# Moving the gate's modulation row out of the stage boundaries of a two-layer conditioned transformer

**Profile.** How to read it: one execution, slowest core, us unless ns; L and a number is a source line. 1 busy time by engine, 2 the same in 40 slices (tenths; PEclk the granted TensorE clock), 3 DMA queues, 4 the chain that set the end, 5 groups by cost and what they waited for, 6 DMA issues and landing times.

```text
span 486.0 us, 6147 instructions; the slowest of 8 cores (481.1 to 486.0 us)
## 1 busy us (share of the span) xinstructions
PE 448.1 (92%) x2261; PEld 296.9 (61%) x2261; DVE 278.7 (57%) x355; ACT 199.5 (41%) x326; POOL 123.4 (25%) x124
## 2 busy tenths in 40 slices
PE   1779999999998999999989898899999799999996
PEld 0557664333475888888758764343337478888874
DVE  1467845757565954534446787876646166614225
ACT  1371135567427523322373344554672464102000
POOL 5421005113222500200138699345231100000000
PEclk9979999999998999999999998898999689999999
DMA  7949921536407283142052054276340614300002
GB/s 199 293 148 246 207 70 58 131 87 168 140 15 246 25 305 130 29 162 86 1 194 88 1 131 111 47 192 153 67 151 25 217 43 146 114 1 0 1 0 86
DMA packets 30759, 54.87 MB, mean 113 GB/s; under 512 B 3637, under 2 KB 4917, under 8 KB 30730
## 3 DMA queue, kind: packets, MB, share of 16 engines
q1 hardware_dynamic: 29722, 54.40, 39.5%
q10 hardware_dynamic: 1008, 0.08, 0.1%
HBM read 40.71 MB, written 1.05 MB: 86 GB/s over the span
## 4 chain that ended last, share of the span: by engine, by line
PE 67%; issue 12%; DVE 8%; POOL 3%; DMA 3%; ACT 2%; POOLq 2%; SPq 1%; DVEq 1%; ACTq 0%
PE psum L609 10%; PE psum L610 9%; PE psum L611 9%; PE psum L752 6%; PE psum L742 5%; PE psum L760 5%; PE psum L724 4%; DVE row_max L1075 3%; DMA raw<-in_qk 3%; PE psum L622 3%; PE psum L624 3%; PE psum L623 3%; POOL sinv L1140 2%; PE psum L775 2%; PE psum L776 2%
## 5 line engine op out<-in xcount | busy, mean ns | idle before, releaser
L1075 DVE TENSOR_REDUCE row_max<-psum 128x2 f32<-128x1024 f32 x64 | 75.0, 1216 | 19.5 <-PE psum L724 19.5
L930 ACT ACTIVATE probs<-psum 128x512 f32<-128x512 f32 x128 | 66.1, 605 | 40.1 <-PE psum L742 40.1
L609 PE MATMUL psum<-h_high,w_high 128*128 128x512 f32 (+1 forms) x184 | 74.5, 405 | 5.4 <-DVE h_low L1051 5.3
L610 PE MATMUL psum<-h_low,w_high 128*128 128x512 f32 (+1 forms) x184 | 73.0, 397 | 0.0
L611 PE MATMUL psum<-h_high,w_low 128*128 128x512 f32 (+1 forms) x184 | 72.8, 396 | 0.0
L609 PEld LDWEIGHTS psum<-h_high,w_high 128*128 128x128 f32 (+1 forms) x184 | 35.1, 191 | 16.0 <-issue 7.5
L622 PE MATMUL psum<-stacks,qk 128*128 128x512 f32 (+1 forms) x108 | 42.3, 392 | 0.2 <-DVE stacks L472 0.2
L624 PE MATMUL psum<-stacks,qk 128*128 128x512 f32 (+1 forms) x108 | 42.1, 390 | 0.0
L623 PE MATMUL psum<-stacks,qk 128*128 128x512 f32 (+1 forms) x108 | 42.1, 390 | 0.0
L742 PE MATMUL psum<-stacks 98*128 98x512 f32 x128 | 40.1, 433 | 0.3
L611 PEld LDWEIGHTS psum<-h_high,w_low 128*128 128x128 f32 (+1 forms) x184 | 35.0, 190 | 8.0
(11 more groups left out here) (131 smaller groups left out, 718.3 us busy)
## 6 DMA issues: line engine op xcount, KB each, us to landing
raw<-in_mod SPq DMA_DIRECT2D x12, 1024.0 KB, 5.3
stacks<-qk SPq DMA_DIRECT2D x96, 128.0 KB, 2.5
raw<-in_a SPq DMA_DIRECT2D x6, 1024.0 KB, 8.0
raw<-in_down SPq DMA_DIRECT2D x6, 1024.0 KB, 6.3
raw<-in_qk SPq DMA_DIRECT2D x4, 1024.0 KB, 11.5
raw<-in_v SPq DMA_DIRECT2D x2, 1024.0 KB, 7.6
raw<-in_proj SPq DMA_DIRECT2D x2, 1024.0 KB, 7.8
raw<-in_g SPq DMA_DIRECT2D x2, 1024.0 KB, 5.3
```

The costliest lines, as they stand in the source:

```text
L609: pe.matmul(target, sh, mh, start=(i == 0), stop=False)
L610: pe.matmul(target, sh, ml, start=False, stop=False)
L930: act.activation(probs[:, kt % 2, h, :], bank[b], ACT.Exp, scale=SCALE).then_inc(*exped.post((l, g, kt, h)))
L1075: dve.tensor_reduce(row_max[:, g % 2, heads, qt], psum[:, b:b + 2, :], AX.X, ALU.max).then_inc(*max_read.post((l, g, qt, pair)))
```

**Starting point.**

- time, median of 3 runs: 486.8 us (485.83 to 544.66)
- time of the profiled execution: 487.83 us
- its span on the slowest core (core 3): 486.0 us
- spans of the eight cores: 481.1 to 486.0 us
- mean granted TensorE clock, cores 0 and 3: 0.989 and 0.968
- TensorE matmul busy: 448.1 us (92%)
- VectorE, ScalarE, GpSimd busy: 278.7, 199.5, 123.4 us
- chain that ended last: TensorE, issue, VectorE: 67%, 12%, 8%

**Reference program.**

```python
# layer 0
mod = silu(c) @ w_ada + b_ada
shift_msa, scale_msa, gate_msa, shift_mlp, scale_mlp, gate_mlp = split(mod, 6, axis=1)
h = layer_norm(x) * (1 + scale_msa) + shift_msa
q, k, v = h @ w_qkv
o = softmax(q @ k.T * scale) @ v
x = x + gate_msa * (o @ w_proj + b_proj)
h2 = layer_norm(x) * (1 + scale_mlp) + shift_mlp
x = x + gate_mlp * (gelu(h2 @ w_fc1 + b_fc1) @ w_fc2 + b_fc2)
# layer 1: RMS norms with weights, q and k normed and rotated, and the MLP
x = x + gate_mlp * ((silu(h2 @ w1.T) * (h2 @ w3.T)) @ w2.T)
```

**Patch.** The gate's row is made on TensorE after the last turn, its copy comes after the modulation, and its spreading with the bias addition goes behind the first products of the next stage. In `tail()` of stages 0 and 2 ScalarE's apply of tile 1 now comes ahead of the copy of the shift row, and the statistics of tile 3 ahead of the read of the picked shift. Idle transposes: 4 after the gate row at each boundary, and 4 more ahead of the last turn for stages 0 and 2 (before: 2 and 3 in stage 1, 3 in the others). The gate's spread takes PSUM bank b + 3 in place of b + 1. No work is left out.

```diff
-        outs = [("mod_out", l, shift, b + 3), ("mod_out", l, scale, b), ("mod_out", l, gate_of, b + 1)]
+        outs = [("mod_out", l, shift, b + 3), ("mod_out", l, scale, b)]
         if stage == 1:
 
             s = [product[0], update[0], product[1], stats[0], update[1], product[2], apply[0], stats[1], update[2], turn[0],
                  product[3], apply[1], stats[2], turn[1], rows[0], rows[1], update[3], stats[3], apply[2], copies[0], turn[2],
-                 outs[0], copies[1], rows[2], outs[1], copies[2], ("occupy", 2, b + 2), apply[3], turn[3], outs[2],
-                 ("occupy", 3, b)]
+                 outs[0], copies[1], outs[1], apply[3], turn[3], rows[2], ("occupy", 4, b)]
         else:
-            s = [*product, update[0], stats[0], update[1], stats[1], update[2], apply[0], copies[0], turn[0], rows[0], rows[1],
-                 stats[2], update[3], apply[1], turn[1], outs[0], copies[1], apply[2], stats[3], turn[2], outs[1], rows[2],
-                 copies[2], apply[3], turn[3], outs[2], ("occupy", 3, b + 2)]
-        return s + [("whole", n)] + [("modulate", n, c) for c in range(DC)] + [("gate", l, gate_of)]
+            s = [*product, update[0], stats[0], update[1], stats[1], apply[0], update[2], apply[1], stats[2], turn[0],
+                 rows[0], copies[0], update[3], turn[1], rows[1], apply[2], copies[1], stats[3], outs[0], turn[2],
+                 outs[1], apply[3], ("occupy", 4, b + 2), turn[3], rows[2], ("occupy", 4, b)]
+        return s + entry(n) + [copies[2]], [("mod_out", l, gate_of, b + 3), ("gate", l, gate_of)]
+
+    def entry(n):
+
+        return [("whole", n)] + [("modulate", n, c) for c in range(DC)]
...
-            s += Q(0, 0) + Q(0, 1) + [("rms", 0, 0), ("split", ("v", 1, 0), "parts", "dve")] + Q(0, 2)
+            s += Q(0, 0) + Q(0, 1) + gate_steps + [("rms", 0, 0), ("split", ("v", 1, 0), "parts", "dve")] + Q(0, 2)
...
         for j in range(CHUNKS[l]):
             s += [(up, l, j) for up in ("a", "g")[:l + 1]]
+            if j == 1 - l:
+                s += gate_steps
```

More of the change, by code:

```diff
@@ L160, in schedule @@
           ("split", ("qk", 0, 0), "dve", "dve", "pool"), ("mod_out", 0, SCALE_MSA, 7), ("turn", 0, 3), ("occupy", 13, 4)]
-    s += [("whole", 0)] + [("modulate", 0, c) for c in range(DC)]
+    s += entry(0)
     for l in range(2):
@@ L228, in schedule @@
         s += [("inverse", l, NG - 1), ("scale", l, NG - 1), ("o_split", l, NG - 1)]
-        s += tail(2 * l, [("proj", l, 0, 0, DC - 1), ("proj", l, 1, 0, DC - 1), ("proj", l, 0, DC - 1, DC),
+        t, gate_steps = tail(2 * l, [("proj", l, 0, 0, DC - 1), ("proj", l, 1, 0, DC - 1), ("proj", l, 0, DC - 1, DC),
                           ("proj", l, 1, DC - 1, DC), ("proj", l, 2, 0, DC), ("proj", l, 3, 0, DC)])
+        s += t
         if l == 0:
@@ L250, in schedule @@
         if l == 0:
-            s += tail(1, last)
+            t, gate_steps = tail(1, last)
+            s += t
         else:
```

**Predicted.** Prediction: TensorE, busy 92% of the span, starves at three stage boundaries on a serial chain for the last token tile. Sum: 486.8 - 6.7 + 3.0 = 483.1, so 483.0 us; range 479.5 to 486.2 us.

**After the run.** The kernel needs nearly the same time, 0.21% more.

The changed kernel takes 488.53 us (median of 22 runs) against 487.59 us for the kernel before in the same comparison: a ratio of 1.0021, interval 1.0013 to 1.003. It is slower by about 1 us. A later comparison gave 1.0017 (0.9989 to 1.0044), which alone does not tell the two apart. Some executions of either kernel run with several cores at a lower granted clock and take 15 to 58 us longer, and the ratios leave these out. The profiled execution of the changed kernel took 488.56 us; its slowest core is core 2 with a span of 486.7 us. The page shows work on the engines that has hardly moved.

What follows compares the result with a forecast made beforehand.

Steps and rivals of the forecast that it cites:

- What bounds the boundaries: At three stage boundaries TensorE starves on one serial chain for the last token tile, from update to next stage's first product.
- First boundary, 2.4 us gained: Last tile's statistics ahead of the picked-shift wait, gate copy gone: last turn (transposes) near 146.4 instead of 148.82, 2.4 us gained.
- Second boundary, 1.3 us gained: Gate copy, started at 246.33 after waiting 1.74 us, leaves the last apply's way; scale pick moves up: about 1.3 us gained.
- Third boundary, 3.0 us gained: ScalarE's 3.91 us wait for the gate row goes; turn near 383.4 instead of 386.61, taken as 3.0 us gained.
- The gate's spread among the products, 3.0 us given back: Three spreads of the gate row over all partitions, 1.02 us measured once, now among products keeping TensorE busy: 3.0 us lost.
- 0.5 us for the bank that VectorE must read first: VectorE must read the gate's bank before the fourth hidden chunk may use it: 0.5 us added.
- 0.5 us for a clock that falls less often: Granted clock expected to fall less often: 0.5 us taken off the time.
- The way it could end slower: Gate-bank stalls of 1.5 us per boundary, and half clock stretching gate row and transposes beyond modulation, half the gain lost: 488.5 us.

**Why the prediction was wrong.**

The prediction gave 483.0 us, a gain of 3.8 us, with a range up to 486.2; measured were 488.53 us, a loss of 0.94 us. The step that failed is one that the prediction put at nothing: what the gate's late read does to VectorE's own order. The main cause is the place of one VectorE instruction. The addition that reads the gate row ahead of layer 1's attention stands in front of the first reduction of squares there; it waited 6.01 us for TensorE, while the squares behind it had been ready for 3.00 us, and the chain of squares, inverse roots and rotation reached TensorE 4.3 us late (279.05 instead of 274.73 on core 0). About 3 us of this are the instruction's place; the other 1.2 us go with TensorE's clock behind the boundary. With this one instruction moved behind the second reduction, and nothing else, the kernel took 485.14 us, 3.45 us less than a variant on the same chip that has it in place and only ten more idle transposes (488.59), and the attention stretch went from 130.36 to 125.89 us. With the second boundary alone changed, the same stretch grew from 125.5 to between 129.3 and 130.6 us.

The loss is bound to where it was measured. On the chip where the instruction was moved, the kernel before took 491.47 us instead of 487.6, so there even the variant with the instruction in place was 0.6% faster than it; why the kernel before is slower on that chip stays open.

- **What bounds the boundaries** was right: a serial chain for the last token tile, with TensorE starved behind it.
- **First boundary, 2.4 us gained** was right: 2.2 us. The last turn came 6.61 instead of 8.85 us after the last product.
- **Second boundary, 1.3 us gained** was wrong. The last turn did come 1.65 us earlier, but the first product then followed it 1.39 us later than before, so 0.26 us were gained. The step that failed here is that I followed the transposes only. The modulation also needs the scale, and its scaling on VectorE took 1.33 us instead of 0.24 us, until a fill of 3.51 us on GpSimd ended. With the fill held back the scaling took 0.17 us, and the stretch from last turn to first product 2.62 instead of 3.78 us. In the kernel before the scaling came later against the fill (from 245.32 us, the fill ended at 245.54) and the last turn ended later than both. The Trainium skill, "SBUF — State Buffer", section "SBUF: two separate sides", says that GpSimd and a VectorE instruction in a 2-port mode share a pair of ports, that whichever starts first holds it for its whole instruction, and that the other fully blocks. The two ends, 245.95 and 245.92 us, agree with it; the mode of the scaling is not in the trace.
- **Third boundary, 3.0 us gained** was nearly right: 2.35 us on the median core. The rows behind the 3.0 were of core 3, whose clock was at 0.50 from 383 to 390 us; its last turn came 11.44 us after its last product, against 9.19 on the others, and 6.84 in the changed kernel. So up to 2.25 us of what core 3 gained are the clock's, and not the order's.
- **The gate's spread among the products, 3.0 us given back** was right in size for the two MLPs, which took 0.87 us (layer 1) and 1.46 us (layer 0) more; that this is the spread of about 1 us, in layer 0 with the bank's wait of the next point, is argued from its length and was not tested by an edit. In layer 1's attention it cost nothing that shows: with VectorE's instruction moved, TensorE kept this work and still waited 1.10 us for the rotated queries, and the stretch took 125.89 us, against 125.95 with the spread back in the boundary.
- **0.5 us for the bank that VectorE must read first** named the wrong price of the same instruction. On core 0 TensorE waited 0.25 us for the gate's read, in the first MLP:

```profile
159.01 0.50 PE L616 MATMUL psum<-h_high,w_high 128*128 128x512 f32 x1 [0.25 <-DVE gate L1035]
```

  I looked at whom the addition keeps from a PSUM bank, and not at what stands behind it in VectorE's own order. This is the step that cost the 3.45 us. The Trainium skill, "TensorE: Matmul & The Clock Gate", section "Architectural detail: the array is 16× 32×32, not 1× 128×128", calls ScalarE's and VectorE's queues strictly first in, first out; VectorE's 6.01 us of waiting, with the next instruction's operand there from 254.82 on, agrees.
- **0.5 us for a clock that falls less often** was wrong in sign. In layer 1's attention every core of the kernel before spent 10.2 to 10.4 us at 1.2 GHz, and the changed kernel's cores 13.7 to 19.1 us. Behind the second boundary core 0's granted clock was 0.57 from 249 to 253 us, against 1.00 before, after TensorE had waited 1.72 us for the modulation (1.19 before). Ten more idle transposes brought it back to 1.00 there and the first reduction 1.24 us nearer, but the clock then fell more later on (0.53 from 301 to 312 us), the whole stretch had a mean of 0.93 on core 0 against 0.95 without them, and no time was gained. The cost of this to the whole kernel stays open.
- **The way it could end slower** named 488.5 us, which is what was measured, but by stalls on the gate's bank of 1.5 us at each boundary and a gate row that outlasts the modulation. Neither happened: TensorE waited for that bank once, for 0.25 to 0.28 us on the eight cores, and at all three boundaries TensorE had done the gate row and the transposes and then waited 0.80, 1.72 and 1.15 us (core 0) for the first product's operands. So that the number agrees is chance.

Sum by the stretches of the median core: the boundaries gave 2.2 + 0.3 + 2.4 = 4.9 us, the stages took 1.5 + 4.9 + 0.9 = 7.2 us (from the unrounded medians). On core 0 the attention stretch grew by 4.16 us (125.50 to 129.66), as much as its transposes slid against its first product (4.18). The median core's 4.90 us holds another 0.7 us. It goes with the clock: the four cores with 13.7 us at 1.2 GHz took 129.7 to 130.1 us and the four with 17 to 19 us took 130.7 to 131.2, though no edit tested this.

**What to carry to other kernels.**

When a step leaves a boundary, follow it on every engine that takes part in it, and for each ask what stands behind it in that engine's order and how late its operand will now be. A short read of 0.7 us is free only where its engine waits anyway, and expensive in front of the instruction that opens the next serial chain; here that one read cost 3.45 us of a rearrangement of three boundaries whose whole outcome was a loss of 0.94. And when a wait on one path is shortened, list what else ends at the same place, since the next one may be a fraction of a microsecond behind.

**What the runs showed of the hardware.**

A VectorE scaling of 128x4 elements took 0.17 us alone and 1.33 us beside a GpSimd fill of two partitions by 4096 columns, ending 0.03 us after it, while two small VectorE additions during the same fill (0.16 us each, one operand in PSUM) were not held. The fill wrote only two partitions and disturbed all the same. In the kernel before, the same scaling started 0.22 us ahead of the fill's end (245.54) and took 0.24 us:

```profile
245.32 0.24 DVE L1018 TENSOR_SCALAR modT<-modT 128x4 f32<-128x4 f32 x1
```

GpSimd's own first small operation of the chain showed the reverse: 2.24 us beside VectorE's weight split of 2.28 us, and 0.27 us alone.

```profile
254.22 2.24 POOL L1145 TENSOR_SCALAR sinv<-ssum 128x16 f32<-128x16 f32 x1 [8.75 <-DVE ssum L1069]
256.61 2.94 POOL L1147 TENSOR_TENSOR sinv<-sinv,minus_half 128x16 f32<-128x16 f32 x1
259.63 0.27 POOL L1145 TENSOR_SCALAR sinv<-ssum 128x16 f32<-128x16 f32 x1
```

These rows are GpSimd's timeline on core 0 with the one VectorE instruction moved; the split there runs from 254.05 to 256.33.
